# Moving GpSimd's low part to the head of its loop, and accumulating by operand on TensorE, in a quantised two-layer kernel

## The diff under test

In GpSimd's loop the low part of step p - 2 moves from behind the sum and normalisation of step p + 1 to ahead of them. On TensorE the steps 4 to 14, other than the last of each quarter (7, 11, 15), use the order that steps 0 to 3 had: all high x high products, then all high x low, then a wait for the low part, then low x high. The function is extended for later quarters: it clears the banks at each quarter's start and waits there until ScalarE has emptied each bank.

```diff
             for p in range(6, STEPS + 1):
+                if p - 2 < LAST:
+                    low_weff(p - 2)
                 if p + 1 < STEPS:
                     weigh(p + 1)
                     normalise(p + 1)
-                if p - 2 < LAST:
-                    low_weff(p - 2)
...
             def accumulate_by_parts(k):
 
-                j = k % NJ
+                q, j = k // NJ, k % NJ
+                first = j == 0
                 weff_hi_wait(pe, k)
                 for t in range(OP):
-                    high_wait(pe, W[j * OP + t])
+                    if q == 0:
+                        high_wait(pe, W[j * OP + t])
                     for i in range(QI):
                         for h in range(2):
+                            if first and t == 0 and q:
+                                pe.wait_ge(m_raw, 4 * (q - 1) + 2 * i + h + 1)
                             t_.matmul(acc[2 * i + h][:], weff_hi[:, k % 3, t, i * P:(i + 1) * P],
-                                      w_hi[:, j * OP + t, h * HB:(h + 1) * HB], start=(k == 0 and t == 0), stop=False)
+                                      w_hi[:, j * OP + t, h * HB:(h + 1) * HB], start=first and t == 0, stop=False)
                 if k in (1, 2):
                     delta_product(k + 5)
                 for t in range(OP):
-                    low_wait(pe, W[j * OP + t])
+                    if q == 0:
+                        low_wait(pe, W[j * OP + t])
...
                 if k == LAST:
                     turn_u(0)
-                accumulate(k)
+                if k % NJ == NJ - 1:
+                    accumulate(k)
+                else:
+                    accumulate_by_parts(k)
+                    accumulate_u(k)
```

## The program it belongs to

```python
# layer 0: weight (1024, 1024), lora_A (64, 1024), lora_B (1024, 64)
lora_delta = lora_B @ lora_A * (LORA_ALPHA / LORA_RANK)      # 32 / 64
cb = codebook / jnp.clip(jnp.max(jnp.abs(codebook)), 1e-08)  # 8 levels
scale = jnp.exp(scale_log)
wg = (weight + lora_delta).reshape(O, I // GROUP, GROUP)     # GROUP = 128
normalized = wg / scale
thresholds = (cb[:-1] + cb[1:]) * 0.5
idx = jnp.searchsorted(thresholds, normalized, side='left')
quantized = cb[idx]
w = (quantized - normalized) + normalized
w_eff = (w * scale).reshape(O, I) + lora_delta
x = x + x @ w_eff.T                                          # x (8, 256, 1024)
# layer 1: W (1024, 1024), one rank-16 adapter for each batch
x = x + x @ W + (x @ lora_A[ids]) @ lora_B[ids]
```

## Baseline

| what | value |
|---|---|
| time, median of 3 runs (lowest, highest) | 343.44 us (343.42, 343.72) |
| the profiled execution's own time, and its span | 343.34 us, 341.1 us |
| TensorE matmul busy (PE) | 315.0 us, 92% |
| VectorE busy (DVE) | 174.0 us, 51% |
| ScalarE busy (ACT) | 150.0 us, 44% |
| GpSimd busy (POOL) | 100.4 us, 29% |

### One profiled run, no edit

The page is one execution under the profiler, slowest core; times in us unless marked ns, Lnnn a source line. Parts: engine busy times, 40 slices in busy tenths (PEclk is TensorE's granted clock), DMA queues, the critical chain, the costliest instruction groups (busy, mean ns, idle before and its releaser), DMA issues.

```text
span 341.1 us, 4472 instructions
## 1 busy us (share of the span) xinstructions
PE 315.0 (92%) x1498; PEld 263.2 (77%) x1498; DVE 174.0 (51%) x308; ACT 150.0 (44%) x243; POOL 100.4 (29%) x98
## 2 busy tenths in 40 slices
PE   1577988899999999999999999999999999999996
PEld 1455766688788788888888888888888888888884
DVE  6999999999999995342420420420420420410000
ACT  3898987977978942261410310310310402401000
POOL 0799999488659438000000000000000000000000
PEclk9998999999999999999999999999999999999999
DMA  6973110111103005014351241331340530310011
GB/s 191 343 249 114 34 32 31 33 33 34 60 32 124 2 0 184 2 31 154 138 172 61 94 154 61 123 134 50 123 181 3 178 130 0 123 62 27 37 61 61
DMA packets 13186, 31.17 MB, mean 91 GB/s; under 512 B 2290, under 2 KB 7666, under 8 KB 12146
## 3 DMA queue, kind: packets, MB, share of 16 engines
q1 hardware_dynamic: 13170, 30.98, 26.3%
HBM read 22.58 MB, written 8.39 MB: 91 GB/s over the span
## 4 chain that ended last, share of the span: by engine, by line
PE 77%; POOL 10%; ACT 5%; DVE 3%; issue 2%; DMA 0%; SPq 0%; ACTq 0%; POOLq 0%; DVEq 0%
PE acc L1073 16%; PE acc L1074 16%; PE acc L1075 16%; PE acc L972 6%; PE acc L974 5%; PE acc L973 5%; PE ps_u L1065 4%; POOL w_lo L412 4%; ACT mask L529 3%; PE acc L1081 2%; POOL weff_lo L445 2%; POOL norm L436 1%; POOL a_lo L412 1%; PE q_ps L1075 1%; PE q_ps L1073 1%
## 5 line engine op out<-in xcount | busy, mean ns | idle before, releaser
L1073 PE MATMUL acc<-m_hi,x_hi 128*128 128x512 f32 x240 | 93.5, 389 | 0.0
L1074 PE MATMUL acc<-m_lo,x_hi 128*128 128x512 f32 x240 | 93.5, 389 | 0.0
L1075 PE MATMUL acc<-m_hi,x_lo 128*128 128x512 f32 x240 | 93.4, 389 | 0.0
L795 DVE SCALAR_TENSOR_TENSOR q_ps<-mask,dcb,q_ps 128x512 f32<-128x512 uint8 x96 | 73.5, 766 | 1.7 <-ACT mask L529 0.7
L529 ACT ACTIVATE mask<-norm,negbrk 128x512 uint8<-128x512 f32 x96 | 61.5, 716 | 4.8 <-POOL norm L436 3.8
L893 DVE COPY y<-acc 128x512 f32<-128x512 f32 x15 | 10.4, 691 | 101.9 <-PE acc L1081 101.9
L1075 PEld LDWEIGHTS acc<-m_hi,x_lo 128*128 128x128 f32 x240 | 45.1, 188 | 9.4
L1073 PEld LDWEIGHTS acc<-m_hi,x_hi 128*128 128x128 f32 x240 | 45.1, 188 | 9.1
L1074 PEld LDWEIGHTS acc<-m_lo,x_hi 128*128 128x128 f32 x240 | 45.1, 188 | 9.1
L972 PE MATMUL acc<-w_hi,weff_hi 128*128 128x512 f32 x96 | 37.8, 393 | 4.8 <-POOL weff_lo L445 3.2
L667 ACT ACTIVATE y<-acc 128x512 f32<-128x512 f32 x15 | 8.9, 590 | 72.0 <-PE acc L1081 72.0
(11 more groups left out here) (110 smaller groups left out, 448.1 us busy)
## 6 DMA issues: line engine op xcount, KB each, us to landing
x_raw<-xT SPq DMA_DIRECT2D x8, 1024.0 KB, 4.9
y_out<-y SPq DMA_DIRECT2D x15, 512.0 KB, 2.7
stage<-w SPq DMA_DIRECT2D x8, 512.0 KB, 6.0
b_raw<-lora_b SPq DMA_DIRECT2D x64, 64.0 KB, 2.2
wraw<-weight SPq DMA_DIRECT2D x14, 256.0 KB, 3.1
stage<-weight SPq DMA_DIRECT2D x2, 256.0 KB, 6.8
stage<-lora_a SPq DMA_DIRECT2D x8, 64.0 KB, 2.7
y_out<-y SPq DMA_DIRECT2D x2, 256.0 KB, 2.0
```

Source lines behind the costliest of these rows:

```text
L795: v.scalar_tensor_tensor(out=bank, in0=mask[:, k % 2, n - 1, :], scalar=dcb[:, n:n + 1], in1=bank, op0=ALU.mult, op1=ALU.add).then_inc(sel ...
L1073: t_.matmul(bank, x_hi[s][:, i, tok], m_hi[:, i, cols], start=(i == 0), stop=False)
L1074: t_.matmul(bank, x_hi[s][:, i, tok], m_lo[:, i, cols], start=False, stop=False)
L1075: t_.matmul(bank, x_lo[s][:, i, tok], m_hi[:, i, cols], start=False, stop=False)
```

## Timing with the edit

Run time went up by 3.2%.

The changed kernel takes 354.7 us (median of 4 runs, 354.4 to 354.76) against 343.43 us (343.38 to 343.72) for the kernel before, measured beside it: a ratio of 1.0322 (95% interval 1.0306 to 1.0337), so about 11.3 us slower. The profiled span grew from 341.1 to 352.6 us, by 11.5 us.

A forecast was written before the change was run, and what follows sets the result against it. A closed ring over GpSimd and ScalarE, about 8.05 us a step against VectorE's 6.95, was to bound the kernel, starting TensorE's step 13 about 10.8 us later and moving all behind it: 354.2 us expected, range 351.2 to 357.0.

The forecast's parts named there:

- a ring over two engines: GpSimd and ScalarE loop: each step becomes one closed ring of about 8.05 us against VectorE's 6.95; before, a turn covered two steps.
- The sum: ScalarE's high part of step 13: 69.2 + 3.7 + 7 x 8.05 + 2.4 = 131.7 us, where it was at 118.55.
- a turn of 8.05 us: GpSimd and ScalarE: high to low part 0.55, two low operations 1.4, sum 1.37, normalisation 1.04, six masks 3.7 us.
- seven turns and two emptyings of 1.2 us each: After the masks of step 8: 7 x 8.05 us, plus 2.4 us for ScalarE emptying accumulators in steps 10 and 14.
- a first set of masks at 69.2 us: ScalarE's masks of step 8 start at 69.2 instead of 66.52 us, after GpSimd's normalisation ends by 69.17.
- the high part of step 13 at 131.7 us: ScalarE's high part of step 13 moves from 118.55 to 131.7 us; both halves are there at 132.4.
- start step 13 about 10.8 us later: TensorE starts step 13 about 10.8 us later; steps 13 to 15 and the whole token stage move with it.
- the row of 121.58: TensorE's timeline in the kernel before: it began step 13 at 121.58 us and ran without a real gap from there.
- TensorE's new order buys nothing at the end: TensorE may start on the high part alone; low-part waits were only 3.2 us, time saved before step 13 is spent waiting.
- The strongest way to a faster kernel: GpSimd's low part arrives early, ring never closes, TensorE saves most of 3.2 us, near 341 us; chance of faster 0.03.

## Afterwards

### Why the time came out as predicted

**The main cause.** Moving GpSimd's low part ahead of the next value's sum and normalisation closes a ring over two engines that turns once a step: ScalarE's high part of step k, GpSimd's low part of k, GpSimd's sum and normalisation of step k + 3, ScalarE's six masks of k + 3, and then ScalarE's high part of k + 1. A turn took 8.04 to 8.10 us, where VectorE, which had set the pace, needs 6.95 us a step. With that one move alone the kernel took 355.58 us against 343.51 for the kernel before; the whole change took 354.7 us.

**It is the ring's length that counts, not the wait.** With the whole change, but GpSimd's sum put ahead of the low part and only the normalisation behind it, GpSimd's wait for ScalarE and all the work stayed, a turn fell to 6.71 us, and the kernel took 344.69 us. With 0.72 us of useless work put into the ring of the whole change a turn grew to 8.79 us and the kernel took 360.97 us. GpSimd's idle time, 28% busy in the whole span, was no slack: it lay inside the ring, waiting for ScalarE.

**The sum.** The prediction added up a turn of 8.05 us, seven turns and two emptyings of 1.2 us each from a first set of masks at 69.2 us, and put the high part of step 13 at 131.7 us. It came at 131.95. The ring's first masks started at 69.33, turns took 8.04 to 8.10 us, and the two in which ScalarE empties accumulators 9.29 us. The lengths were read rightly; that the start was met to 0.1 us is in part luck. The prediction took it from a low part that began 0.91 us behind its high part in the kernel before (64.49 to 65.40 us); in the changed kernel it began 0.56 us behind it, but the profile of the changed kernel ran about 0.45 us later by then.

**From there to the end.** The prediction let TensorE start step 13 about 10.8 us later and moved everything behind it by as much. TensorE started at 132.71 us, 11.1 us behind the row of 121.58 on which the prediction stood, and the time grew by 11.3 us. That row was not the step's first matmul; the step had begun at 121.42, another 0.2 us. The 0.45 us by which the changed kernel's profile was late were there before the ring closed (the masks of step 7, the last that did not wait in it, started at 61.25 against 60.80 us).

**One step was wrong.** The prediction said that TensorE's new order buys nothing at the end, since time saved ahead of step 13 is spent waiting for the high part. It does buy something. It let step 13 itself start at 132.71 us, on the high part alone; with the old order and GpSimd's low part moved, TensorE waited for the low part too (there at 133.61) and started at 133.76, and the kernel took 355.58 instead of 354.7 us. The prediction used this start in its own sum and yet called it worthless. Alone, with GpSimd's loop as before, the new order brought 342.25 us, 0.4% less (ratio 0.996, interval 0.9944 to 0.9977). So the change as a whole joins a loss of about 12 us to a gain of about 1 us.

**The strongest way to a faster kernel** that the prediction named was that the low part comes early enough for the ring never to close, so that VectorE's pace stays and the time is near 341 us. The ring closed at once: the masks of step 8 already waited for GpSimd, and every set behind them did.

The Trainium skill, "Perfetto Trace Analysis", section "Optimization Strategy", says of a gap that repeats on the engine that should be busy that it can mean too few buffers. Here VectorE shows such a gap eight times, 9.6 us in all, with the same buffers as the kernel before, which has none of them; another order of GpSimd's operations took all but 0.4 us of them away. In this case the cause was a ring of waits, not a lack of buffers.

### What to carry to other kernels

Before moving an operation on an engine with much idle time, follow what it waits for back to the engine itself: if the path returns, add up one turn, divide it by the number of steps it spans, and compare that with the step of the engine that sets the pace. A move that turns a ring of two steps into a ring of one adds no work, but each step then has to pay for a whole turn instead of half of one. Inside such a loop, put what the next step needs ahead of the wait for what the last step left; moving just one operation (1.37 us) out of the ring was enough here.

### What was not expected of the hardware

TensorE's granted clock fell behind some of its gaps, and cost time where TensorE was on the chain that ended last. In the kernel with two useless GpSimd operations put into the ring, TensorE was busy for 5.89 of the 7.90 us ahead of step 13, and in the first 4.1 us of that step the clock was 0.58, so mostly at 1.2 GHz instead of 2.4. Its first 16 matmuls of the step took 5.51 us (3.47 + 2.04), against 3.93 us (2.12 + 1.81) in the changed kernel, whose records show 1.00 there. That is 1.6 us on top of the 5.2 us of the ring, and together they make the 6.8 us by which the profiled spans differ (359.4 and 352.6 us). A gap did not always bring it: with GpSimd's low part moved and TensorE's old order, TensorE was busy for 6.44 of the 8.70 us ahead of step 13, and the clock stayed at 1.00 behind them. Why one gap brings the fall and another does not stays open here. In the changed kernel the clock was low as well (0.77 from 115 to 120 us), but there TensorE was not on the chain that ended last: its four runs, at mean clocks of 0.985 to 0.995, took 354.4 to 354.76 us with no order between the two.
